# Queries and keys of the second layer's attention: three bfloat16 parts on 101 rows, or two float32r parts on 52 rows of a row half

## The chip, the cores and the metric

The kernel runs on one core of one Trainium2 chip. The metric is the device time of one execution in microseconds (us), the median over runs.

## The reference, cut to what matters

Two conditional attention layers in float32 follow each other, for 4 sequences of 512 tokens with 256 features. The first layer's attention has no token-by-token matrix. The second is ordinary softmax attention with 16 heads of 16 features:

```
xn = layernorm(x)
q  = (xn @ q_w + q_b).reshape(B, T, 16, 16);  k, v likewise
att = einsum('bnhl,bmhl->bnmh', q, k) + (1 - mask) * -1e6
att = softmax(att, axis=2)
y  = einsum('bnmh,bmhl->bnhl', att, v)
h  = silu(layernorm(y) * (1 + scale) + shift) @ out_w + out_b;   x = x + h
```

Scale and shift come from a conditioning vector. Every head of every sequence needs a 512 x 512 matrix of scores: 4 x 16 of them.

## The kernel before, in words

All data is in the core's on-chip memory; the five engines run hand-written programs that meet at semaphores. Layer 0 takes the first third of the time, layer 1 the rest. Layer 1 is written as `turn(pre, att_b, post)`, called five times: `turn(0, None, None)`, `turn(1, 0, None)`, `turn(2, 1, 0)`, `turn(3, 2, 1)` and `turn(None, 3, 2)`, and then `last_post`. In one turn the sequence `att_b` gets its attention while `pre` gets its norm, projections and splitting, and `post` its output norm, activation and output projection. A turn has 16 steps (`STEPS`): step s is group g = s // 4 of four heads and key tile m = s % 4 (128 keys).

**Exact products.** To multiply float32 queries and keys at the bfloat16 rate, each is written as a sum of three bfloat16 parts and six products of parts are stacked along the contraction: 6 x 16 = 96 rows, then 3 rows for the mask (as three parts) and 2 rows for the negated row maximum (as two parts). `q_stack` and `k_stack` hold these rows for each head. The parts of a feature tile f are made thus: `take_qk` (ScalarE, L563) writes `qk`; `first_part` (ScalarE, L571) rounds to the first part; `split` (GpSimd, L485) subtracts; `second_part` (ScalarE, L575) rounds the rest; `split` (L488) subtracts again, into the third part. `keep` (SyncE, L368) writes each part to its places of a scratch in HBM; `load_stack` (L376, L378) reads the stacked rows back, head by head. GpSimd runs in each turn `norm(3, post)`, `split(pre, 0)`, `plus_bias` (L478, L479: the residual's bias, 128 x 1024), `split(pre, 1)`, in that order.

**Two score matrices.** `maximum` computes queries by keys (tensor engine, L1336, 99 rows) into one of two banks of PSUM, from which VectorE takes the row maximum (L990). When a group of four heads is through, `split_max` (VectorE, L998 to L1000) makes two bfloat16 parts of the negated maxima, `turn_max` (L1349) transposes them on the tensor engine, `take_max_row` (ScalarE, L666) copies 8 x 512 numbers and `load_max` (SyncE, L387) puts them into `q_stack`. Then `scores` computes keys by queries with the maximum already subtracted (L1365, 101 rows) into one of three banks, `exponential` (ScalarE, L658) writes `probs`, and `weigh` (L1381) multiplies by the values: float32, four heads in four column strips of 32, 8 instructions. The maxima run six steps ahead of the scores.

**Order on the tensor engine.** In `turn` each step takes four heads hh: scores, maximum; after hh 0 the second half of the previous step's side work (`side(s - 1, 1)`); after hh 1 `weigh(s - 1)` and, in every fourth step, `turn_max`; after hh 2 `side(s, 0)`. Side work is one float32 half of 128 x 512 or two of 128 x 256 (L1191, L1205), or two transposes. It is placed by tables: projections of queries and keys at steps 3, 4, 7 and 8 (`PRE_AT`), values at 11 and 12, output projection at 9 and 10 (`OUT_AT`), transposes at 1, 2, 5 and 6. Below, the time from one `weigh` to the next is called an interval; a **heavy** interval holds both halves of a projection, a **light** one none. `scores` number u waits for the exponential of u - 3, `maximum` number i for the row maximum of i - 2. The queue is in order, so whoever waits holds up all behind it.

## Time and profile before

| | us |
|---|---|
| median of 3 runs (446.9 to 447.67) | 447.61 |
| the profiled execution: span from first to last instruction | 445.0 |
| its own time beside the span | not listed apart; the median of the runs is 2.6 above the span |
| busy in the span: tensor engine | 401.5 |
| VectorE | 330.9 |
| ScalarE | 243.0 |
| GpSimd | 89.8 |
| mean granted clock of the tensor engine, share of full | 0.973 |

Engines are called PE (tensor engine; PEld its weight loads), DVE (VectorE), ACT (ScalarE), POOL (GpSimd) and SP (SyncE). An instruction of PE is listed with its whole passage, so that the next one may start before it ends: what counts for the sum is from start to start, which the chain of waits shows. A float32 matmul is listed as two instructions, as is its weight load.

### The profile page before, as it was taken

To read this page: it belongs to the slowest core of one execution; us is meant where nothing else is said; L and a number is where in the kernel's file an instruction comes from. 1 tells how busy PE (TensorE), PEld (TensorE's weight loads), DVE (VectorE), ACT (ScalarE), POOL (GpSimd) and SP (SyncE) were. 2 spreads that over 40 slices of the span, in tenths; PEclk is the share of its full clock that TensorE was granted. 3 is DMA by queue.
4 is the path that set the end of the run, shared out by engine and by line. 5 is a ranking of instruction groups with operands and counts; after the bars stand their busy time and mean duration, and the time that the engine had idled before them with its cause. 6 is when DMAs were issued, how large, how long until landed. Compare 5 with 4: busy or idle time off the path is not lost.

```text
span 445.0 us, 6566 instructions
## 1 busy us (share of the span) xinstructions
PE 401.5 (90%) x1971; PEld 184.4 (41%) x1971; DVE 330.9 (74%) x709; ACT 243.0 (55%) x432; POOL 89.8 (20%) x82
## 2 busy tenths in 40 slices
PE   8198998989985899999988999998999998989986
PEld 4045647474473523433522334542343542233334
DVE  4955897989746798676778877788887777888223
ACT  1014253431543116777665787666788657667742
POOL 2950313113035101043101125101024300000000
PEclk9789899999997999999998999999999999999999
DMA  8910000000056401036611026632024552000101
GB/s 244 380 66 2 0 25 0 24 1 1 1 177 178 145 24 50 2 119 192 193 46 28 1 74 184 195 100 74 1 71 135 179 162 73 1 1 1 49 0 47
DMA packets 25768, 36.08 MB, mean 81 GB/s; under 512 B 2120, under 2 KB 21000, under 8 KB 25744
## 3 DMA queue, kind: packets, MB, share of 16 engines
q1 hardware_dynamic: 25744, 35.79, 25.7%
q8 instruction: 12, 0.20, 0.2%
q14 instruction: 12, 0.10, 0.1%
HBM read 20.96 MB, written 14.69 MB: 80 GB/s over the span
## 4 chain that ended last, share of the span: by engine, by line
PE 62%; DVE 20%; issue 7%; ACT 6%; POOL 3%; DMA 1%; SPq 0%; DVEq 0%; ACTq 0%; POOLq 0%
PE ps L1381 12%; PE ps L1205 12%; PE ps L1365 9%; PE ps L1336 9%; DVE row_max L990 8%; PE ps L1191 4%; PE ps L1199 3%; DVE stats L802 2%; PE ps L1176 2%; PE ps L1251 2%; ACT probs L658 2%; POOL rstd L473 2%; PE ps L1395 1%; DVE xn_in L825 1%; DVE xn_mid L825 1%
## 5 line engine op out<-in xcount | busy, mean ns | idle before, releaser
L990 DVE TENSOR_REDUCE row_max<-ps 128x1 f32<-128x512 f32 x256 | 167.5, 686 | 45.0 <-PE ps L1336 44.2
L658 ACT ACTIVATE probs<-ps 128x512 f32<-128x512 f32 x256 | 142.3, 595 | 64.0 <-PE ps L1365 63.3
L1336 PE MATMUL ps<-k_stack,q_stack 99*128 99x512 bf16 x256 | 98.5, 385 | 7.5 <-DVE row_max L990 5.7
L1365 PE MATMUL ps<-q_stack,k_stack 101*128 101x512 bf16 x256 | 96.5, 383 | 5.0 <-ACT probs L658 5.0
L1381 PE MATMUL ps<-probs,v 128*32 128x512 f32 x512 | 70.9, 612 | 0.0
L1365 PEld LDWEIGHTS ps<-q_stack,k_stack 101*128 101x128 bf16 x256 | 24.5, 97 | 66.2 <-ACT probs L658 36.2
L1336 PEld LDWEIGHTS ps<-k_stack,q_stack 99*128 99x128 bf16 x256 | 25.0, 98 | 55.7 <-DVE row_max L990 38.3
L471 POOL TENSOR_TENSOR var_eps<-mean_var,eps_col 128x4 f32<-128x4 f32 x15 | 3.0, 199 | 193.3 <-DVE mean_var L809 193.3
L1205 PE MATMUL ps<-w_out,tanh_h 128*128 128x256 f32 x128 | 30.6, 380 | 0.2
L1114 PE MATMUL ps<-zeros 128*128 128x512 bf16 x87 | 27.7, 416 | 1.2 <-DVE zeros L749 1.2
L1205 PE MATMUL ps<-w_qv,xn_t 128*128 128x512 f32 x64 | 28.8, 592 | 0.0
L485 POOL TENSOR_TENSOR qk_rest<-qk,qk_part 128x1024 f32<-128x1024 f32 x8 | 17.1, 2136 | 57.0 <-ACT qk_part L571 57.0
L1205 PEld LDWEIGHTS ps<-w_out,tanh_h 128*128 128x128 f32 x128 | 24.1, 190 | 6.7 <-DVE tanh_h L835 1.8
L582 ACT ACTIVATE probs<-probs,k_negmax 128x512 f32<-128x512 f32 x8 | 5.8, 722 | 37.9 <-DVE k_negmax L868 37.9
L1199 PE MATMUL ps<-xn_t,w_k 128*128 128x512 f32 x32 | 16.9, 678 | 9.5 <-DVE w_qv L766 9.5
L488 POOL TENSOR_TENSOR qk_part<-qk_rest,qk_part 128x1024 bf16<-128x1024 f32 x8 | 17.0, 2128 | 41.4 <-ACT qk_part L575 41.4
L1381 PEld LDWEIGHTS ps<-probs,v 128*32 128x32 f32 x512 | 11.2, 108 | 22.5 <-issue 18.4
L547 ACT COPY xn_t<-ps 128x512 f32<-128x512 f32 x16 | 8.9, 581 | 21.1 <-PE ps L1176 20.6
L563 ACT ACTIVATE qk<-ps,bias_col 128x512 f32<-128x512 f32 x16 | 11.0, 687 | 16.8 <-PE ps L1191 16.8
L479 POOL TENSOR_TENSOR x<-x,vec 128x1024 f32<-128x1024 f32 (+1 forms) x8 | 18.9, 2363 | 0.0
L1205 PE MATMUL ps<-w_v,xn_t 128*128 128x256 f32 x64 | 17.5, 397 | 0.8 <-ACT qk L563 0.8
L666 ACT COPY max_row<-ps 8x512 bf16<-8x512 bf16 x16 | 8.9, 559 | 16.4 <-PE ps L1349 16.4
(135 smaller groups left out, 519.0 us busy)
## 6 DMA issues: line engine op xcount, KB each, us to landing
scratch<-qk_part SPq DMA_DIRECT2D x16, 384.0 KB, 3.2
q_stack<-scratch SPq DMA_DIRECT2D x16, 384.0 KB
k_stack<-scratch SPq DMA_DIRECT2D x16, 384.0 KB
scratch<-qk_part SPq DMA_DIRECT2D x16, 256.0 KB, 2.5
scratch<-qk_part SPq DMA_DIRECT2D x16, 128.0 KB, 1.8
x<-in_x SPq DMA_DIRECT2D x1, 1536.0 KB, 13.6
out<-x SPq DMA_DIRECT2D x3, 512.0 KB, 3.2
mask_wide<-in_mask_BxSx_fk SPq DMA_DIRECT2D x4, 256.0 KB, 3.2
```

What stands on the lines that cost most here:

```text
L479: nc.gpsimd.tensor_tensor(tokens_of(b), tokens_of(b), bias_out[:, layer:layer + 1, :].to_broadcast([P, NT, D]), ALU.add).then_inc(plus_rea ...
L485: nc.gpsimd.tensor_tensor(qk_rest[:, f, :, :], qk[:, f, :, :], qk_part[:, 0, f, :, :], ALU.subtract).then_inc(rest_ready.sem, 1)
L488: nc.gpsimd.tensor_tensor(qk_part[:, 2, f, :, :], qk_rest[:, f, :, :], qk_part[:, 1, f, :, :], ALU.subtract).then_inc(part2_ready.sem, 1)
L658: nc.scalar.activation(probs[:, s % PROBS, hh, :], ps[:, SCORES + u % 3, :], ACT.Exp).then_inc(probs_ready.sem, 1)
L990: nc.vector.tensor_reduce(row_max[:, g, n, m:m + 1], ps[:, MAXIMA + i % 2, :], AX.X, ALU.max).then_inc(a_read.sem, 1)
L1114: mm(ps[:, bank, :], zeros[:, 0:P], zeros[:, :], start=True, stop=True)
L1191: last = mm(ps[:, bank, :], wt[:, half, o * P:(o + 1) * P], xn_t[1][:, half, :], start=(half == 0), stop=(half == KT - 1))
L1199: last = mm(ps[:, bank, :], wt[:, f, o * P:(o + 1) * P], xn_t[0][:, f, :], start=(f == 0), stop=(f == KT - 1))
L1205: last = mm(out_cols, left[:, f, n * P:(n + 1) * P], wt[:, f, 0:width], start=(f == 0), stop=(f == KT - 1))
L1336: mm(ps[:, MAXIMA + i % 2, :], q_stack[0:K_MAX, h, n * P:(n + 1) * P], k_stack[0:K_MAX, h, :], start=True, stop=True).then_inc(a_ps.sem, 1)
L1365: mm(ps[:, SCORES + u % 3, :], k_stack[0:K_EXP, g * HG + hh, m * P:(m + 1) * P], q_stack[0:K_EXP, g * HG + hh, :], start=True, stop=True). ...
L1381: last = mm(ps[32 * hh:32 * hh + 32, OUTPUT, :], v1[:, m, g * HG + hh, :], probs[:, s % PROBS, hh, :], start=(m == 0), stop=(m == NT - 1))
```

## The change: what it does, and the diff

Queries, keys, the mask's bias and the maxima are split into two parts: the first is rounded to float32r (a 4-byte format of the tensor engine), the second is the rest. Three products of parts are stacked: 3 x 16 = 48 rows, 2 for the mask, 2 for the maximum, 52 in all. The stacks are 4-byte, with an even head on partitions 0 to 51 and the odd one beside it on 64 to 115. `second_part` and the second subtraction of `split` go. The reduction negates, so `split_max` has two instructions. The transposes of the maxima and the row of maxima are float32. On the tensor engine scores come in pairs (even head, odd head), then maxima in pairs; `side(s - 1, 1)`, `weigh` and `turn_max` all stand between the two halves of a step, `side(s, 0)` behind the second half. `load_stack` has six DMAs in place of three. At set-up the mask's two parts are made by two instructions of GpSimd with one of ScalarE between them, in place of six of GpSimd.

```diff
-SPLIT = 6 * DH1
+HALF = 64
+SPLIT = 3 * DH1
-R_MAX = R_MASK + 3
+R_MAX = R_MASK + 2
-PLACES_Q = (slice(0, 3), slice(3, 5), slice(5, 6))
-PLACES_K = (slice(1, 6, 2), slice(2, 5, 2), slice(0, 1))
+PLACES_Q = (slice(0, 3, 2), slice(1, 2))
+PLACES_K = (slice(0, 2), slice(2, 3))
...
-        q_stack = sb("q_stack", [P, H1, T], BF16)
-        k_stack = sb("k_stack", [P, H1, T], BF16)
+        q_stack = sb("q_stack", [P, H1 // 2, T], F32R)
+        k_stack = sb("k_stack", [P, H1 // 2, T], F32R)
...
+        max_part = sb("max_part", [P, G, NT, 2 * HG])
+        max_row = sb("max_row", [2 * HG, G, T])
...
-        scratch = nc.dram_tensor("scratch", (KT, 2, SPLIT, P // DH1, T), BF16, kind="Internal").ap()
+        scratch = nc.dram_tensor("scratch", (KT, 2, SPLIT, P // DH1, T), F32, kind="Internal").ap()
...
             def load_stack(b, g):
...
-                for side, stack in enumerate((q_stack, k_stack)):
-                    sp.dma_start(stack[0:SPLIT, g * HG:(g + 1) * HG, :], scratch[f, side, :, h:h + HG, :]
+                pairs = slice(g * HG // 2, (g + 1) * HG // 2)
+                for odd in range(2):
+                    for side, stack in enumerate((q_stack, k_stack)):
+                        sp.dma_start(stack[HALF * odd:HALF * odd + SPLIT, pairs, :].bitcast(F32),
+                                     scratch[f, side, :, h + odd:h + HG:2, :]).then_inc(stack_loaded[g].sem, 16)
+                    r = HALF * odd + R_MASK
+                    sp.dma_start(k_stack[r:r + 2, pairs, :].bitcast(F32),
+                                 mask1_scratch[bass.ds(b, 1)].rearrange("a r t -> r a t").to_broadcast([2, HG // 2, T])
                                  ).then_inc(stack_loaded[g].sem, 16)
...
             def split(b, f):
 
                 pool.wait_ge(part0_ready.sem, part0_ready.at(b, f + 1))
-                nc.gpsimd.tensor_tensor(qk_rest[:, f, :, :], qk[:, f, :, :], qk_part[:, 0, f, :, :], ALU.subtract
-                                        ).then_inc(rest_ready.sem, 1)
-                pool.wait_ge(part1_ready.sem, part1_ready.at(b, f + 1))
-                nc.gpsimd.tensor_tensor(qk_part[:, 2, f, :, :], qk_rest[:, f, :, :], qk_part[:, 1, f, :, :], ALU.subtract
-                                        ).then_inc(part2_ready.sem, 1)
+                nc.gpsimd.tensor_tensor(qk_part[:, 1, f, :, :], qk[:, f, :, :], qk_part[:, 0, f, :, :], ALU.subtract
+                                        ).then_inc(part1_ready.sem, 1)
...
             def take_qk(b, f, side, bank):
...
+                if side == 0 and not first(b):
+                    act.wait_ge(part1_ready.sem, part1_ready.at(b - 1, f + 1))
...
             def first_part(b, f):
...
-                nc.scalar.copy(qk_part[:, 0, f, :, :], qk[:, f, :, :]).then_inc(part0_ready.sem, 1)
-
-            def second_part(b, f):
-                act.wait_ge(rest_ready.sem, rest_ready.at(b, f + 1))
-                nc.scalar.copy(qk_part[:, 1, f, :, :], qk_rest[:, f, :, :]).then_inc(part1_ready.sem, 1)
+                nc.scalar.copy(qk_part[:, 0, f, :, :].bitcast(F32R), qk[:, f, :, :]).then_inc(part0_ready.sem, 1)
...
+                act.wait_ge(s_mask_bias, 1)
+                nc.scalar.copy(mask1_part[:, 0, :].bitcast(F32R), mask1_bias).then_inc(s_mask_hi, 1)
...
-                nc.scalar.copy(max_row[:, g, :], ps[0:2 * HG, TURNED, 0:T // 2].bitcast(BF16)
-                                      ).then_inc(max_row_ready.sem, 1)
+                nc.scalar.copy(max_row[:, g, :], ps[0:2 * HG, TURNED, :]).then_inc(max_row_ready.sem, 1)
...
-                nc.vector.tensor_reduce(row_max[:, g, n, m:m + 1], ps[:, MAXIMA + i % 2, :], AX.X, ALU.max
+                nc.vector.tensor_reduce(neg_max[:, g, n, head:head + 1], ps[:, MAXIMA + i % 2, :], AX.X, ALU.max, negate=True
                                         ).then_inc(a_read.sem, 1)
...
-                step(nc.vector.tensor_scalar(max_part[:, g, :, 0, :], row_max[:, g, :, :], -1.0, None, ALU.mult))
-                step(nc.vector.tensor_tensor(max_rest[:, g, :, :], row_max[:, g, :, :], max_part[:, g, :, 0, :], ALU.add))
-                nc.vector.tensor_scalar(max_part[:, g, :, 1, :], max_rest[:, g, :, :], -1.0, None, ALU.mult
+                step(nc.vector.tensor_copy(parts[:, :, :, 0, :].bitcast(F32R), by_side))
+                nc.vector.tensor_tensor(parts[:, :, :, 1, :], by_side, parts[:, :, :, 0, :], ALU.subtract
...
+                n, head = 2 * (m % 2) + j // 2, g * HG + 2 * (m // 2) + j % 2
+                rows, q = slice(HALF * (head % 2), HALF * (head % 2) + K_MAX), head // 2
...
-                mm(ps[:, MAXIMA + i % 2, :], q_stack[0:K_MAX, h, n * P:(n + 1) * P], k_stack[0:K_MAX, h, :],
+                mm(ps[:, MAXIMA + i % 2, :], q_stack[rows, q, n * P:(n + 1) * P], k_stack[rows, q, :],
                    start=True, stop=True).then_inc(a_ps.sem, 1)
...
-                    last = nc.tensor.transpose(ps[0:2 * HG, TURNED, n * P // 2:(n + 1) * P // 2].bitcast(BF16),
-                                               max_part[:, g, n, :, :].rearrange("p a h -> p (a h)"), ident_bf[:, :])
+                    last = nc.tensor.transpose(ps[0:2 * HG, TURNED, n * P:(n + 1) * P], max_part[:, g, n, :], ident)
...
-                mm(ps[:, SCORES + u % 3, :], k_stack[0:K_EXP, g * HG + hh, m * P:(m + 1) * P], q_stack[0:K_EXP, g * HG + hh, :],
+                rows, q = slice(HALF * (hh % 2), HALF * (hh % 2) + K_EXP), (g * HG + hh) // 2
+                mm(ps[:, SCORES + u % 3, :], k_stack[rows, q, m * P:(m + 1) * P], q_stack[rows, q, :],
                    start=True, stop=True).then_inc(s_ps.sem, 1)
...
-                    for hh in range(HG):
+                    for two in range(2):
                         if att_b is not None:
-                            scores(att_b, s, hh)
+                            scores(att_b, s, 2 * two)
+                            scores(att_b, s, 2 * two + 1)
                         if b is not None:
-                            maximum(b, g, m, hh)
+                            maximum(b, g, m, 2 * two)
+                            maximum(b, g, m, 2 * two + 1)
                             if att_b is None:
-                                keep_warm(1, 2)
+                                keep_warm(2, 2)
...
-                        if hh == 0:
+                        if two == 0:
                             side(pre, post, s - 1, 1)
...
-                        if hh == 1:
 
                             if att_b is not None and s >= 1:
                                 weigh(att_b, s - 1)
...
-                        if hh == 2:
+                        else:
                             side(pre, post, s, 0)
```

## Rows read from the trace of the kernel before

**Rows 1.** Windows of turns: us; PE, PEld, DVE, ACT, POOL busy; PEclk; DMA

```profile
162.00:228.00 66.00, 63.88 (x327) 23.34 (x325) 51.36 (x105) 44.73 (x81) 12.20 (x8) 1.00 0.32 98
...
299.50:369.50 70.00, 66.29 (x353) 27.36 (x354) 57.24 (x120) 49.98 (x91) 13.42 (x10) 1.00 0.32 99
369.50:428.00 58.50, 53.93 (x301) 18.63 (x303) 37.58 (x80) 43.30 (x84) 1.22 (x2) 1.00 0.08 24
```

**Rows 2.** Chain of waits in time, one heavy interval: start us, us, what

```profile
353.99 1.00 PE ps L1381 x8
354.99 0.32 PE ps L1365
355.31 0.22 PE ps L1336
355.53 0.86 PE ps L1205 x4
356.39 0.22 PE ps L1365
...
358.57 0.99 PE ps L1381 x8
```

**Rows 3.** Groups of instructions by line and form: busy, mean ns, idle before

```profile
L990 DVE TENSOR_REDUCE row_max<-ps 128x1 f32<-128x512 f32 x256 | 167.5, 686 | 45.0 <-PE ps L1336 44.2
...
L1336 PE MATMUL ps<-k_stack,q_stack 99*128 99x512 bf16 x256 | 98.5, 385 | 7.5 <-DVE row_max L990 5.7
L1365 PE MATMUL ps<-q_stack,k_stack 101*128 101x512 bf16 x256 | 96.5, 383 | 5.0 <-ACT probs L658 5.0
L1381 PE MATMUL ps<-probs,v 128*32 128x512 f32 x512 | 70.9, 612 | 0.0
...
L1336 PEld LDWEIGHTS ps<-k_stack,q_stack 99*128 99x128 bf16 x256 | 25.0, 98 | 55.7 <-DVE row_max L990 38.3 <-issue 9.1
```

**Rows 4.** Windows of single intervals: one heavy, two light

```profile
284.07:288.65 4.58, 4.58 (x26) 2.38 (x25) 3.39 (x6) 2.52 (x6) 2.13 (x1) 1.00 0.53 175
293.66:296.97 3.31, 3.18 (x18) 0.77 (x17) 2.75 (x7) 2.34 (x5) 0.00 (x0) 1.00 0.01 2
296.97:300.48 3.51, 3.38 (x22) 1.05 (x21) 3.23 (x7) 2.21 (x6) 0.00 (x0) 1.00 0.02 7
```

**Rows 5.** Timeline of VectorE, end of the first turn: start us, us, engine

```profile
156.96 4.87 DVE L990 TENSOR_REDUCE row_max<-ps 128x1 f32<-128x512 f32 x8
```

**Rows 6.** Chain of waits, transposes of maxima (L1349), of outputs (L1395)

```profile
350.21 0.20 PE ps L1349 x4
...
362.71 0.44 PE ps L1395 x4
```

**Rows 7.** Groups of instructions, the splitting of the maxima

```profile
L998 DVE TENSOR_SCALAR max_part<-row_max 128x16 bf16<-128x16 f32 x16 | 3.3, 203 | 0.4
```

**Rows 8.** Chain of waits, the middle of turn(3, 2, 1)

```profile
335.60 1.03 ACT qk_part L575
...
339.81 0.98 DVE tanh_h L835
340.79 1.00 issue
```

**Rows 9.** Timeline, VectorE and GpSimd, 269 to 274 us

```profile
269.09 2.37 POOL L479 TENSOR_TENSOR x<-x,vec 128x1024 f32 x1
...
269.96 2.04 DVE L835 SCALAR_TENSOR_TENSOR tanh_h<-tanh_h,half_h 128x512 f32<-128x512 f32 x1
...
273.13 0.68 DVE L835 SCALAR_TENSOR_TENSOR tanh_h<-tanh_h,half_h 128x512 f32<-128x512 f32 x1
```

**Rows 10.** Windows around a fall of the clock in turn(2, 1, 0)

```profile
237.50:241.50 4.00, 2.68 (x15) 1.10 (x12) 3.66 (x10) 2.08 (x4) 1.01 (x1) 1.00 0.00 0
241.50:245.50 4.00, 4.00 (x20) 1.38 (x19) 2.09 (x7) 1.48 (x3) 0.00 (x0) 0.57 0.00 0
```

**Rows 11.** DMA issues by form: KB each

```profile
q_stack<-scratch SPq DMA_DIRECT2D x16, 384.0 KB
```

More of the change, by code:

```diff
@@ L219, in build @@
         part0_ready = counted("part0_ready", KT)
[L220 removed]
         part1_ready = counted("part1_ready", KT)
[L222 to L224 removed]
+        part_kept = [counted(f"part_kept{f}", 4 * 16) for f in range(KT)]
+        stack_loaded = [counted(f"stack_loaded{g}", 6 * 16) for g in range(G)]
         v_ps = counted("v_ps", 2)
@@ L360, in keep @@
             def keep(b, f, part):
-                ready = (part0_ready, part1_ready, part2_ready)[part]
+                ready = (part0_ready, part1_ready)[part]
                 for side, places in enumerate((PLACES_Q[part], PLACES_K[part])):
-                    to = scratch[f, side].rearrange("(j l) h t -> (l h) j t", j=6)[:, places, :]
-                    n = len(range(*places.indices(6)))
+                    to = scratch[f, side].rearrange("(j l) h t -> (l h) j t", j=3)[:, places, :]
+                    n = len(range(*places.indices(3)))
                     if side == 0:
@@ L636, in both @@
                 a_half(b + 1, 1)
-                if early:
-                    second_part(0, 0)
             layer0(act, stage_a, both)
@@ L702, in read_side @@
                             first_part(pre, k // 2)
-                    seconds = FIRST_SECOND_PART if first(pre) else SECOND_PART
-                    if s in seconds:
-                        second_part(pre, seconds[s])
             def turn(pre, att_b, post, beside=lambda s: None):
```

83 lines of the change are left out of this document (32 added, 51 removed).

## The prediction

> **What bounds the kernel now.** The 447.61 us are the median; the profiled execution has a span of 445.0 us, and I work on that span and add the 2.6 us between the two at the end. Read first the windows of the turns [rows 1]: in each of the turns with attention the tensor engine is busy 92 to 97% of the time, VectorE 64 to 82%, ScalarE 68 to 74%. The tensor engine leads, but a busy share by modelled passages flatters it, so read next the chain of waits inside one heavy interval [rows 2]. There the chain never leaves the tensor engine: weigh about 0.99, a score behind it 0.32, seven more score or maximum matmuls at 0.22, two side halves at 0.86. Sum: 0.99 + 0.32 + 7 x 0.22 + 2 x 0.86 = 4.57, and the window of such an interval measures 4.58 [rows 4]. I count 24 heavy intervals: 6 in turn(1, 0), 8 each in the two full turns, 2 in the last.
>
> Light intervals are different. Their work on the tensor engine is 2.85 us by the same rows, yet they take 3.31, or 3.51 where a transpose of maxima falls in [rows 4]. VectorE's four row maxima follow each other at 4.87 / 8 = 0.61 us [rows 5], so 2.44 us of the 3.31 is theirs, and the rest is that only two banks hold maxima: VectorE empties both while weigh runs and then waits the 0.385 us passage of the next maximum [rows 3]. So only in the heavy intervals does cheaper tensor work convert into time one for one.
>
> **The pair, the central term.** The change replaces two matmuls in a row (2 x 0.22 = 0.44) by an even and an odd head side by side. Call p what a pair takes. No row shows a float32r matmul, nor two row halves at work. Lower bound: one bfloat16 matmul, 0.22 [rows 2]. For the other side there are two rows. Four float32 transposes move 512 columns in 0.44 where four bfloat16 ones take 0.20 [rows 6]: 4-byte data passing once still took twice the time, so a pair may cost 0.44. And a full float32 matmul takes 0.86 [rows 2], the far end. The nearest evidence that strips overlap is weigh: four heads of float32 in four strips take 0.99, where one such matmul takes 0.86 [rows 2], a factor 1.15. I take one pass at the bfloat16 rate and this factor: p = 0.25. By the Trainium skill, FP8 and Floating Point Precision, section TensorE Precision Notes, true float32 needs four passes and the reduced-precision read of 4 bytes is a format of its own. The trace's 0.86 against 0.22 agrees with four passes; that float32r is one pass at full rate no row shows.
>
> **Changes of array mode.** This term speaks against the change. Today the array leaves its full mode only for weigh, and the score behind it costs 0.32 in place of 0.22 [rows 2]: 0.10 for a change. In a heavy interval side work, full height, now stands between pairs in half height: pair to side twice, and side to pair once, are three more changes; the one into weigh was there. I take 0.10 each, bounds 0 and 0.2 (a change that hides nothing of the 0.098 weight load [rows 3] nor of the rest). The Trainium skill's TensorEngine Tiling, Key Properties, says that changing the mode drains the engine. Waiting out a whole passage would be 0.385 - 0.22 = 0.16 a change, and the sum below would be 24 x 3 x 0.06 = 4 us later.
>
> **The two banks of maxima.** The second maximum of a pair waits for the row maximum before the last one. Let the first maximum of the pair before side(s, 0) start at X. VectorE starts on it at X + 0.43, ends at X + 1.04, ends the second at X + 1.65; the second maximum of the next pair can thus start at X + 1.70. The tensor engine is there at about X + 0.25 + 0.10 + 0.86 + 0.10 + 0.25 = X + 1.56: a new stall of 0.14. Queued behind it are side(s - 1, 1) and weigh, and ScalarE behind those.
>
> **Heavy interval after:** 4 x 0.25 + 1.72 + 0.99 + 0.10 (into the pair behind weigh) + 0.30 + 0.14 = 4.25 against 4.57: -0.32, times 24 = **-7.7 us**.
>
> **Light interval after:** weigh starts at X + 1.70 + 0.32 = 2.02, ends at 3.01, and a score pair of 0.25 brings the next maximum to X + 3.26, against 3.31. About 24 of them run at this rhythm: **-1.2 us**. The six last ones have no maxima and stay.
>
> **Transposes of maxima.** 16 times 0.44 in place of 0.20 [rows 6], plus part of a mode change behind them, say 0.06: 16 x 0.30 = **+4.8 us** (3.8 to 5.4). The negating reduction makes split_max two instructions for three, 0.2 us less [rows 7] 16 times, half of it on the path: **-1.4 us**. ScalarE's copy of 8 x 512 numbers is of the same length, now 4-byte; it has over a step of slack.
>
> **Splitting.** ScalarE's second_part stood on the chain of the full turns, 1.03 us [rows 8]: -2.1 for two. GpSimd no longer waits for it, so plus_bias runs right behind the first subtraction, some 6 us earlier. Before, it fell on VectorE's first silu: 2.04 us where the second takes 0.68 [rows 9], and the chain shows 0.98 there and another 0.98 to 1.00 unaccounted [rows 8]. -1.36 x 2 = -2.7. Together **-4.8 us** (0 to -6).
>
> **Norm of the next sequence,** steps 0 to 2: the transposes of xn now stand behind all four maxima of a step and find their input ready more often: **-1 us** (0 to -4). **First turn:** two maxima, two warming matmuls, 12 pairs; the warming pair delays the next maximum past its 0.61: **+0.8 us**.
>
> **At nothing:** the bytes through the scratch stay (48 rows x 2 KB against 96 x 1 KB: 384 KB an issue [rows 11]); six issues for three delay SyncE by about a microsecond, and loads are due several steps ahead. If that cover is gone the first maximum of a group waits in the queue, 1 us for each of 16 groups at most. The mask's parts now wait for ScalarE at the end of the first stage; the next mask load goes out later but is used later still.
>
> **Sum:** -7.7 - 1.2 + 4.8 - 1.4 - 4.8 - 1.0 + 0.8 = -10.5; 445.0 - 10.5 + 2.6 = **437 us**. With the good ends (p = 0.22, changes free: heavy 4.10, -11.3; light -2; transposes +3.8; -2.7; -5.5; -4) it is -21.7: 426, a little less if VectorE's other work fits better.
>
> **Rivals.**
> - **The pair does not overlap (p = 0.44),** because the halves take turns or because 4-byte columns go at half rate. For it speak the transposes [rows 6]; against it weigh. This is the case where the change doesn't do what it says. Its place is the heavy interval: 1.76 + 1.72 + 1.09 + 0.30 = 4.87, +0.30 x 24 = +7.2; light ones +0.14 x 24 = +3.4; with the remaining terms (-1.6) +9.0: **457 us, slower**. It decides from p = 0.36 on, where heavy intervals break even. With changes at 0.2 it is 464.
> - **The clock falls.** At 241.5 the granted clock is 0.57 for 4 us after 4 us in which the tensor engine was busy only 2.68 [rows 10]: lower level, 1.2 GHz, for most of it. Light intervals will now hold 4 x 0.22 + 0.86 = 1.74 of streaming in 3.26. Running an interval low would add weigh's 0.9 and pairs' 1.0, less the slack, some 1.3 us; if half of the light 28 do, +18: **455 us**. Against: from 370 on the clock stayed at 1.00 with 92% modelled busy [rows 1].
> - **It goes better:** all at its good ends, **426 us** or below.
> - **float32r at the full float32 price (0.86 a pair):** +2.0 in 24 heavy, +1.2 in 28 light ones: about 520 us.
>
> **How the numbers follow.** My case 0.47, better 0.13, no overlap 0.22, clock 0.10, full price 0.04, terms that cancel to nothing 0.04. A measurement can tell about 0.2% (0.9 us) from no change. Faster: 0.47 + 0.13, and nothing of the others, 0.60; same 0.07, which takes in edges of my case and the clock's; slower 0.33. Range: 423 (the better case, a little beyond) to 460 (no overlap with changes at just over 0.1); outside are the full price, the tail of no overlap and an even better overlap. The likeliest case's own range is 426 to 445.
>
> **What would show it.** Right: in a heavy interval the chain has two scores starting within 0.1 us of each other, pairs at 0.25, and the interval near 4.25; weigh to weigh in light ones 3.2 to 3.3; silu at 0.68 twice; L1349's four at 0.44. Wrong: scores 0.22 or more apart within a pair, side work starting over 0.2 late, granted clock below 0.95, or the waits list with maxima waiting on VectorE longer in total by more than 5 us.

## The result, and the profile after

The changed kernel takes 472.65 us, the median of four runs (469.26 to 474.62), against 447.25 (446.75 to 447.67) for the kernel before in the same call: ratio 1.0565, 95% interval 1.0533 to 1.0596. It is slower by 5.6%. The profiled execution has a span of 472.8 us where the one before had 445.0, so 27.8 us are to be found. (Runs that were disturbed are left out of the ratios below and not of the medians.)

The page of the changed kernel, its first, fourth and fifth parts:

```profile
PE 423.9 (90%) x1971; PEld 197.1 (42%) x1971; DVE 331.5 (70%) x692; ACT 233.6 (49%) x425; POOL 71.8 (15%) x70
...
PE 69%; DVE 17%; issue 5%; ACT 5%; DMA 2%; POOL 2%; SPq 1%; DVEq 0%; ACTq 0%; POOLq 0%
...
L974 DVE TENSOR_REDUCE neg_max<-ps 128x1 f32<-128x512 f32 x256 | 167.4, 685 | 65.8 <-PE ps L1321 65.0
...
L1321 PE MATMUL ps<-k_stack,q_stack 50*128 50x512 f32 x256 | 82.9, 457 | 8.8 <-DVE neg_max L974 6.6
L1350 PE MATMUL ps<-q_stack,k_stack 52*128 52x512 f32 x256 | 77.6, 510 | 11.6 <-ACT probs L646 10.3
...
L1350 PEld LDWEIGHTS ps<-q_stack,k_stack 52*128 52x128 f32 x256 | 30.4, 190 | 89.2 <-ACT probs L646 44.3
```

Against [rows 3]: the maxima's matmuls (L1321, before L1336) are busy for 82.9 us in place of 98.5 and the scores (L1350, before L1365) for 77.6 in place of 96.5, so the halves do overlap. But a weight load takes 190 ns where it took 98, and VectorE's reductions, as long as before, now stand idle 65.8 us in front of them in place of 45.0: the tensor engine brings the maxima later.

**Where the time went.** Cut at the first `weigh` of each turn, the windows of the kernel before (us; PE, PEld, DVE, ACT, POOL busy; PEclk; DMA):

```profile
171.23:233.07 61.84, 59.09 (x311) 22.11 (x311) 45.72 (x90) 43.46 (x80) 12.20 (x8) 1.00 0.32 97
233.07:304.50 71.43, 67.79 (x353) 27.63 (x352) 57.07 (x119) 49.84 (x90) 13.42 (x10) 0.98 0.32 97
304.50:374.43 69.93, 66.19 (x353) 27.22 (x353) 57.10 (x119) 49.93 (x91) 13.42 (x10) 1.00 0.32 99
374.43:425.90 51.47, 47.90 (x271) 17.09 (x271) 34.31 (x75) 37.81 (x72) 1.22 (x2) 1.00 0.07 20
```

and those of the changed kernel, cut at the same instructions:

```profile
175.44:240.96 65.52, 60.69 (x311) 24.16 (x310) 45.36 (x81) 40.73 (x77) 8.30 (x6) 1.00 0.36 91
240.96:317.07 76.11, 72.99 (x353) 29.94 (x352) 56.30 (x115) 47.53 (x88) 9.63 (x8) 0.95 0.39 94
317.07:396.40 79.33, 76.53 (x354) 30.72 (x353) 56.32 (x114) 47.29 (x88) 9.63 (x8) 0.88 0.35 87
396.40:453.73 57.33, 50.89 (x272) 20.36 (x270) 34.44 (x72) 37.76 (x73) 1.22 (x2) 1.00 0.09 19
```

The first `weigh` comes 4.2 us later; the turns add 3.7, 4.7, 9.4 and 5.9; behind the last cut both have 19.1 us. No turn became shorter, and turn(3, 2, 1), as much work as turn(2, 1, 0), lost most, at a granted clock of 0.88.

**A heavy interval** in the chain of waits of the changed kernel (start us, us, what), the counterpart of [rows 2]:

```profile
365.43 0.99 PE ps L1366 x8
366.42 0.43 PE ps L1350 x2
366.85 0.23 PE ps L1321 x2
367.08 1.06 PE ps L1190 x4
368.14 0.43 PE ps L1350 x2
368.57 0.39 PE ps L1321 x2
368.96 1.06 PE ps L1190 x4
```

`weigh` (L1366) 0.99 as before. Four half-height matmuls take 0.66 and then 0.82, where four full ones took 0.98 behind `weigh` and 0.88 elsewhere. And the unchanged side work (L1190) takes 1.06 in place of 0.86, twice. Sum 0.99 + 0.66 + 1.06 + 0.82 + 1.06 = 4.59, against 4.57 before and 4.25 forecast. Read by terms: four pairs at 0.25, sides 1.72, `weigh` 0.99, and 0.88 beside them, which is 0.16 in each of the two fours, 0.20 in each side half behind halves, and 0.16 more in the second four, the wait for the banks of maxima. All that the pairs save goes into what stands around them.

**A light interval**, first by the chain of waits (start us, us, what), then some lines of the tensor engine's timeline (with the idle time before):

```profile
400.59 1.00 PE ps L1366 x8
401.58 0.43 PE ps L1350 x2
402.01 0.28 PE ps L1321 x2
402.30 1.29 DVE neg_max L974 x2
...
403.63 0.50 PE ps L1321
```

```profile
401.85 0.40 PE L1321 MATMUL ps<-k_stack,q_stack 50*128 50x512 f32 x2
402.70 0.50 PE L1350 MATMUL ps<-q_stack,k_stack 52*128 52x512 f32 x1 [0.21 <-ACT probs L646]
403.13 1.01 PE L1321 MATMUL ps<-k_stack,q_stack 50*128 50x512 f32 x2
```

Two maxima start together at 401.85. VectorE needs 1.29 us for both, and only then can the last maximum start, at 403.63, with `weigh` behind it at 404.06. The timeline also shows a score that waits 0.21 us for the exponential that empties its bank. That wait is not in the chain: it is over before VectorE is done, so it costs nothing here. `weigh` to `weigh` is 3.54 us in place of 3.31, and 4.07 in place of 3.51 where a transpose of maxima falls in.

**The clock**: windows of the changed kernel around a fall in turn(3, 2, 1), where the kernel before had none:

```profile
312.80:317.00 4.20, 2.87 (x17) 1.13 (x16) 2.16 (x4) 2.74 (x7) 0.00 (x0) 0.90 0.38 93
317.00:322.60 5.60, 4.95 (x21) 1.87 (x20) 4.53 (x14) 3.64 (x8) 0.11 (x1) 0.77 0.49 81
322.60:328.50 5.90, 5.90 (x22) 2.04 (x20) 4.60 (x13) 2.16 (x5) 1.10 (x2) 0.53 0.00 0
328.50:335.30 6.80, 6.80 (x25) 2.43 (x24) 3.31 (x6) 3.22 (x6) 0.00 (x0) 0.50 0.01 2
```

After 4.2 us with 2.87 busy the engine runs for some 18 us mostly at the lower level, 1.2 GHz, though it is modelled busy nearly all the while; the next 6.6 us show 0.64. Among its turns with attention the kernel before had one such fall, of 4 us [rows 10].

**A transfer**, once, in turn(1, 0), by the chain of waits:

```profile
218.49 4.20 DMA q_stack<-max_row
...
222.73 0.50 PE ps L1350
```

The maxima's rows of a group land 4.2 us after their issue, while the DMA engines are busy 0.95 of the time, and the scores wait: that interval takes 5.74 us in place of 4.58. That they stand behind the next stack's loads is argued from the order of the issues, not shown.

### The profile page after: what moved, and what is told of

It reads as the page before. It is cut to its first block, busy times and chain, and to the rows that moved or that the text cites. A ratio compares the mean times of both kernels' runs of the same rounds, so it can differ in the third digit from the quotient of the medians.

```text
span 472.8 us, 6563 instructions
## 1 busy us (share of the span) xinstructions
PE 423.9 (90%) x1971; PEld 197.1 (42%) x1971; DVE 331.5 (70%) x692; ACT 233.6 (49%) x425; POOL 71.8 (15%) x70
## 4 chain that ended last, share of the span: by engine, by line
PE 69%; DVE 17%; issue 5%; ACT 5%; DMA 2%; POOL 2%; SPq 1%; DVEq 0%; ACTq 0%; POOLq 0%
PE ps L1366 13%; PE ps L1190 13%; PE ps L1350 10%; PE ps L1321 9%; DVE neg_max L974 7%; PE ps L1176 6%; PE ps L1184 3%; PE ps L1161 2%; PE ps L1334 2%; PE ps L1099 2%; DVE stats L785 2%; PE ps L1236 2%; PE ps L1169 2%; PE ps L1380 1%; ACT probs L646 1%
## 5 line engine op out<-in xcount | busy, mean ns | idle before, releaser
L974 DVE TENSOR_REDUCE neg_max<-ps 128x1 f32<-128x512 f32 x256 | 167.4, 685 | 65.8 <-PE ps L1321 65.0
L646 ACT ACTIVATE probs<-ps 128x512 f32<-128x512 f32 x256 | 139.4, 596 | 84.6 <-PE ps L1350 84.6
L1321 PE MATMUL ps<-k_stack,q_stack 50*128 50x512 f32 x256 | 82.9, 457 | 8.8 <-DVE neg_max L974 6.6
L1350 PE MATMUL ps<-q_stack,k_stack 52*128 52x512 f32 x256 | 77.6, 510 | 11.6 <-ACT probs L646 10.3
L1366 PE MATMUL ps<-probs,v 128*32 128x512 f32 x512 | 74.3, 644 | 0.0
L1350 PEld LDWEIGHTS ps<-q_stack,k_stack 52*128 52x128 f32 x256 | 30.4, 190 | 89.2 <-ACT probs L646 44.3
L1321 PEld LDWEIGHTS ps<-k_stack,q_stack 50*128 50x128 f32 x256 | 38.2, 195 | 34.9 <-DVE neg_max L974 29.4
L1190 PE MATMUL ps<-w_out,tanh_h 128*128 128x256 f32 x128 | 31.9, 391 | 0.2
L478 POOL TENSOR_TENSOR qk_part<-qk,qk_part 128x1024 f32<-128x1024 f32 x8 | 18.9, 2368 | 85.8 <-ACT qk_part L563 85.8
L1190 PE MATMUL ps<-w_qv,xn_t 128*128 128x512 f32 x64 | 28.8, 592 | 0.0
L1099 PE MATMUL ps<-zeros 128*128 128x512 bf16 x87 | 26.0, 427 | 1.2 <-DVE zeros L733 1.2
L1190 PEld LDWEIGHTS ps<-w_out,tanh_h 128*128 128x128 f32 x128 | 23.2, 190 | 8.6 <-issue 4.0
L654 ACT COPY max_row<-ps 8x512 f32<-8x512 f32 x16 | 8.9, 559 | 20.7 <-PE ps L1334 20.7
L1176 PE MATMUL ps<-xn_t,w_q 128*128 128x512 f32 x32 | 18.4, 662 | 0.5 <-ACT xn_t L537 0.5
L1366 PEld LDWEIGHTS ps<-probs,v 128*32 128x32 f32 x512 | 10.6, 109 | 19.4 <-issue 10.8
L1190 PE MATMUL ps<-w_v,xn_t 128*128 128x256 f32 x64 | 18.0, 403 | 0.8 <-ACT qk L555 0.8
```

What stands on the lines that cost most here:

```text
L478: nc.gpsimd.tensor_tensor(qk_part[:, 1, f, :, :], qk[:, f, :, :], qk_part[:, 0, f, :, :], ALU.subtract).then_inc(part1_ready.sem, 1)
L646: nc.scalar.activation(probs[:, s % PROBS, hh, :], ps[:, SCORES + u % 3, :], ACT.Exp).then_inc(probs_ready.sem, 1)
L974: nc.vector.tensor_reduce(neg_max[:, g, n, head:head + 1], ps[:, MAXIMA + i % 2, :], AX.X, ALU.max, negate=True).then_inc(a_read.sem, 1)
L1099: mm(ps[:, bank, :], zeros[:, 0:P], zeros[:, :], start=True, stop=True)
L1176: last = mm(ps[:, bank, :], wt[:, half, o * P:(o + 1) * P], xn_t[1][:, half, :], start=(half == 0), stop=(half == KT - 1))
L1190: last = mm(out_cols, left[:, f, n * P:(n + 1) * P], wt[:, f, 0:width], start=(f == 0), stop=(f == KT - 1))
```

## The experiments

**The forms by themselves.** A program with bare streams on the tensor engine: 12 matmuls of one form back to back, then five times four of one form followed by one full-height float32 matmul (as half of the side work) or by four float32 strips (as half of `weigh`).

> Computes nothing of the reference: bare streams of 512-column matmuls on the tensor engine, measured start to start. Theory A (the two row halves do overlap, but a float32r weight load of 0.19 us is not hidden when the array changes its mode): float32r on full rows 0.22 each as bfloat16, float32r in alternating halves about 0.17 each (0.34 a pair), bfloat16 in alternating halves about 0.11 to 0.13 each; four in halves followed by a full-height float32 matmul (0.86) take 0.15 to 0.2 longer than their sum, four on full rows take none. Rival B (float32r itself is slower than bfloat16): float32r on full rows 0.3 to 0.44 each, and no extra at the change of mode.

Its timeline, the five streams and then one period with a side half for full bfloat16, bfloat16 halves, full float32r and float32r halves (start us, us):

```profile
7.07 2.75 PE L65 MATMUL ps<-qb 128*128 128x512 bf16 x12
9.76 1.47 PE L68 MATMUL ps<-qb 52*128 52x512 bf16 x12
11.15 3.02 PE L71 MATMUL ps<-qr 128*128 128x512 f32 x12
14.10 1.66 PE L74 MATMUL ps<-qr 52*128 52x512 f32 x12
15.60 2.90 PE L77 MATMUL ps<-qr 52*128 52x512 f32 x12
...
21.88 1.03 PE L65 MATMUL ps<-qb 128*128 128x512 bf16 x4
...
23.61 1.03 PE L65 MATMUL ps<-qb 128*128 128x512 bf16 x4
...
27.14 0.61 PE L68 MATMUL ps<-qb 52*128 52x512 bf16 x4
27.68 1.13 PE L80 MATMUL ps<-q 128*128 128x512 f32 x2
28.74 0.60 PE L68 MATMUL ps<-qb 52*128 52x512 bf16 x4
...
34.61 1.49 PE L71 MATMUL ps<-qr 128*128 128x512 f32 x4
...
36.40 1.49 PE L71 MATMUL ps<-qr 128*128 128x512 f32 x4
...
44.04 0.73 PE L74 MATMUL ps<-qr 52*128 52x512 f32 x4
44.70 1.13 PE L80 MATMUL ps<-q 128*128 128x512 f32 x2
45.76 0.73 PE L74 MATMUL ps<-qr 52*128 52x512 f32 x4
```

From the start of one stream to the next: 2.69 for twelve full bfloat16 matmuls (0.224 each), 2.95 full float32r (0.246), 1.50 float32r in alternate halves (14.10 to 15.60: 0.125 each, a pair 0.25). All in one half (L77) they cost full price again. So float32r goes at nearly the bfloat16 rate and the halves overlap: p = 0.25 is right. But a period of four and a side half is 45.76 - 44.04 = 1.72 in halves and 23.61 - 21.88 = 1.73 full: the four take 0.66 instead of 0.50, and the float32 matmul behind them 1.06 instead of 0.86. That is the heavy interval, with nothing else running. The two other periods say what it hangs on. Full-height float32r takes 1.79, no more than its parts (0.98 + 0.86), so the type alone brings no extra. Halves in bfloat16 take 1.60: the side half behind them is again 1.06, and the four take 0.54 where a stream would give 0.46. The 0.20 on the way out of the halves is thus the half height's; on the way in, the halves cost 0.08 in bfloat16 and 0.16 in float32r. (One float32 matmul of L80 stands in the trace as two instructions.)

**The order alone.** The kernel before, in bfloat16, with two scores, two maxima in a row; side work, `weigh` and the transposes of the maxima move as in the change:

```diff
-                    for hh in range(HG):
+                    for two in range(2):
                         if att_b is not None:
-                            scores(att_b, s, hh)
+                            scores(att_b, s, 2 * two)
+                            scores(att_b, s, 2 * two + 1)
                         if b is not None:
-                            maximum(b, g, m, hh)
+                            maximum(b, g, m, 2 * two)
+                            maximum(b, g, m, 2 * two + 1)
...
```

> The kernel before with only the tensor engine's order of the change: scores in pairs, maxima in pairs, side work, weigh and the transposes of maxima moved as in the change; bfloat16, full rows. Theory A (order costs little where the tensor engine binds, and the loss is the array's mode and weight loads): 447 to 453 us, light intervals 3.3 to 3.4, heavy 4.57. Rival C (the pairing of maxima on two banks is the cause): 457 us or more, light intervals 3.5 or more, and the first maxima before 170 us take 3 us longer.

456.41 us, ratio 1.0179 (1.0111 to 1.0247), span 454.6. In the profiled execution the order alone costs 9.6 us, 2.2 of them ahead of the first `weigh`; it has a fall of the clock of its own in the last turn (0.72 from 398 to 404 us) and none where the kernel before has one. Heavy intervals stay (4.56), light ones take 3.52 and 3.73 where they took 3.31 and 3.51: the 0.2 of the changed kernel's light intervals is there in bfloat16 too. And the wait is the same: from the first maximum to the last one that VectorE holds back it is 1.76 us here (384.88 to 386.64) and 1.78 in the changed kernel, and no score waits there.

**The halves alone.** The changed kernel with the order of before, an even and an odd head alternating between scores and maxima (the diff above, reversed):

> The changed kernel with the order on the tensor engine of the kernel before (score, maximum, score, maximum, side work after the first and the third head). Rival C (pairing is the cause): 450 to 460 us. Theory A (modes and weight loads are the cause): 468 to 480 us, since there are as many changes of mode and fewer overlaps of an even with an odd head.

504.64 us, ratio 1.1299 (1.1223 to 1.1375), above both forecasts. Heavy intervals take 5.11: in this order the halves are entered and left three times each in an interval where the changed kernel enters and leaves them twice. And both full turns start with 23 us at a granted clock of 0.51 and 0.52. The order costs in bfloat16, but in halves it is needed.

**The transposes alone.** The changed kernel with the parts of the maxima in bfloat16 (they are then no longer as exact), so that L1334 is the bfloat16 transpose of before (its identity matrix in bfloat16 is among what the cut leaves out):

```diff
-        max_part = sb("max_part", [P, G, NT, 2 * HG])
+        max_part = sb("max_part", [P, G, NT, 2 * HG], BF16)
...
-                    last = nc.tensor.transpose(ps[0:2 * HG, TURNED, n * P:(n + 1) * P], max_part[:, g, n, :], ident)
+                    last = nc.tensor.transpose(ps[0:2 * HG, TURNED, n * P // 2:(n + 1) * P // 2].bitcast(BF16), max_part[:, g, n, :], ident_bf[:, :])
...
```

> The changed kernel with the maxima's two parts in bfloat16 up to their copy by ScalarE, so that the transposes are the ones of before. The transposes took 0.53 us more of their interval after and 0.20 before; 16 of them: theory A expects 5 us less, 467 us, and the float32 rounding by VectorE that took up to 0.89 us unchanged. If the light intervals are set by VectorE instead, nothing changes, 471 us or more.

466.13 us, ratio 1.0401 (1.0356 to 1.0447), span 464.8. The intervals with a transpose go from 4.07 to 3.75, -0.32 each, about 5 us for 16. The rest of the 8 us of span is not the transposes': the fall in turn(3, 2, 1) is missing here (intervals of 4.56, 4.33, 4.11, 4.92 where the changed kernel has 5.60, 5.88, 6.76, 6.62), another one came in the last turn, and the wait for the maxima's transfer grew (that interval takes 7.55 in place of 5.74).

**More work for the clock.** The changed kernel with each maximum computed twice in the first five steps of a turn with attention:

```diff
+                for _ in range(times - 1):
+                    mm(ps[:, MAXIMA + i % 2, :], q_stack[rows, q, n * P:(n + 1) * P], k_stack[rows, q, :], start=True, stop=True)
...
+                            times = 2 if att_b is not None and s < 5 else 1
```

> The changed kernel with every maximum matmul of steps 0 to 4 issued twice, in the turns with attention: more work for the tensor engine (about 16 x 0.17 to 0.22 us a turn if on the path, up to 10 us in all) at the place where the granted clock fell. Theory D (the sparser array lets the clock fall, and that costs about 10 us in two turns): the falls between 241 and 257 and between 316 and 338 us shorten or vanish, mean clock 0.965 or more, time 463 to 470 in place of 472.7. If the clock does not depend on that: 475 to 482.

477.88 us, ratio 1.068 (1.0621 to 1.0739). The profiled execution is the longest of the four (483.45, mean granted clock 0.943). Its fall behind the start of turn(3, 2, 1) stays, though it is shorter (intervals of 6.47, 5.92, 4.90, 5.39), and new ones appear in the last turn. The three others took 475.16 to 478.5 with a mean clock of 0.964 to 0.971, where the changed kernel has 0.946 to 0.963: so with the added matmuls the mean clock did rise, as theory D says, but the time did not fall. Nothing was won.

**Fewer changes of mode.** The changed kernel with both halves of the side work behind each other, except for the side work of steps 1 and 2:

```diff
                         if two == 0:
-                            side(pre, post, s - 1, 1)
+                            if s - 1 in SPLIT_SIDE:
+                                side(pre, post, s - 1, 1)
...
                         else:
                             side(pre, post, s, 0)
+                            if s not in SPLIT_SIDE:
+                                side(pre, post, s, 1)
```

> The changed kernel with the two halves of the side work together behind the second half of a step (but for the transposes of steps 1 and 2), so that a heavy interval changes the array's mode three times in place of five. Theory A (changes of mode give back what the pairs save): heavy intervals fall from 4.60 to about 4.25 us, light ones stay at 3.54, time 472.7 - 24 x 0.35 = 464 us. Rival (heavy intervals are bound by waits for VectorE): 4.5 or more, 470 us or more.

Plain heavy intervals fall from 4.59 to 4.25, as expected: 0.99 + 0.67 + 1.91 + 0.68. Half of the gain is one change fewer behind the halves (0.20), the other half the wait for the banks of maxima (0.16), which now passes during the longer side work. The time does not follow: 475.21 us, from 466.14 to 478.72 over the four runs, so that no ratio can be given. The profiled one has a granted clock of 0.925 against 0.946, and its first `weigh` comes only at 181.01. But the clock is not all of it: only 8 of the 24 heavy intervals are at 4.25. Those that also hold transposes of the outputs stay at 5.02 or rise to 6.07, and two more in each full turn rise from 4.76 and 5.11 to 5.07 and 5.65, where VectorE's other work (0.68 a piece) comes before the maxima. The eight of turn(3, 2, 1) sum to 39.6 us, against 39.8 in a turn of the changed kernel's order without a fall (the last run below).

**And another order.** In addition to that: one maximum, two scores, one maximum, the odd head's maximum first:

```diff
+                        if b is not None:
+                            maximum(b, g, m, 2 * two)
                         if att_b is not None:
                             scores(att_b, s, 2 * two)
                             scores(att_b, s, 2 * two + 1)
                         if b is not None:
-                            maximum(b, g, m, 2 * two)
                             maximum(b, g, m, 2 * two + 1)
```

> The one before with the order maximum, score, score, maximum in each half of a step, the odd head's maximum first, so that neighbours lie in different halves and the second maximum no longer waits behind the first for VectorE with nothing between. Theory A with the stall of the two banks (C in part): light intervals fall from 3.54 to 3.0 to 3.2, heavy ones stay at 4.25, time about 452 to 456, if the clock does not fall further. If the light intervals are not set by the banks: as the one before.

461.79 us, ratio 1.0352 (1.0295 to 1.0409), some 6 us above the forecast. Light intervals are back at 3.30, not at the 3.0 to 3.2 expected, those with a transpose 3.83 to 4.0, plain heavy ones stay at 4.25. The two scores still stand side by side here, so it was not their banks that held the light intervals. What went is the pair of scores between `weigh` and the first maximum: in a light interval the last maximum starts 1.87 us behind the first, `weigh` at 2.30 and the next first maximum at 3.30, right behind `weigh`, where the changed kernel has 1.78, 2.21 and 3.54. The chain of a heavy one:

```profile
346.74 0.99 PE ps L1367 x8
347.74 0.43 PE ps L1322
348.17 0.24 PE ps L1351 x2
...
348.41 1.92 PE ps L1191 x8
350.33 0.66 PE ps L1322 x2
```

Both side halves take 1.92 together, 2 x 0.86 and one change of 0.20, and each four 0.66 or 0.67: 0.99 + 0.67 + 1.92 + 0.66 is 4.25.

**The good part of the order, in the kernel before.** The second and third interval of turn(2, 1, 0), where [rows 10] has its fall, were shorter in the run with the order alone, 4.36 and 3.95 against 5.47 and 4.94. So: the kernel before with the pairs' order in steps 1 and 2 of the three turns that prepare a sequence beside attention.

```diff
+                    if att_b is not None and pre is not None and s in PAIRED:
+                        for two in range(2):
+                            scores(att_b, s, 2 * two)
+                            scores(att_b, s, 2 * two + 1)
...
+                        continue
```

> The kernel before (bfloat16, 101 rows) with the change's order on the tensor engine in steps 1 and 2 of the full turns alone. In the run with the change's order everywhere intervals 16 and 17 of turn(2, 1, 0) took 4.36 and 3.96 us against 5.47 and 4.94 before, with no fall of the clock: expected 1 to 4 us less than before, 443 to 446.

445.07 us over ten runs against 446.99, ratio 0.9941 (0.9899 to 0.9982): a little faster than both kernels, by 0.6%, which is clear of the noise but small. The fall at 242 is gone; the two intervals are 4.36 and 3.79.

**All amendments together.** The changed kernel with joined sides, the order of four and the bfloat16 parts of the maxima.

> The changed kernel with the three amendments together: both halves of the side work behind each other, the order maximum, two scores, maximum, and the maxima's parts in bfloat16 so that their transposes are. Theory A (the changes of mode, the order and the float32 transposes are separate costs that add): the 8 intervals with a transpose fall from 3.8 to 4.0 to about 3.5, heavy ones stay 4.25, and the time is 461.8 less 5 to 7: 455 to 457 us, ratio 1.02. Rival (the clock takes what is saved, as between joining alone and the changed kernel): the mean granted clock is 0.94 or less and the time stays at 460 to 465.

Ratio 1.0155 (1.0075 to 1.0235), from runs of 451.54 and 455.18 us; the two others took 465.59, the profiled one, and 1157.75. By the ratio some 453 us, a little below the 455 expected; some of the intervals with a transpose of maxima fell from 3.83 to 3.51, others stayed at 3.98. So the costs roughly add. Yet freed of them the version is still slower than the kernel before. Only the 8 plain heavy intervals are at 4.25; those with transposes of the outputs or with VectorE's other work take back what these gain (5.84 for 5.39, 5.42 for 5.01, 4.83 for 4.58). The eight of turn(3, 2, 1) sum to 38.6 us against 39.6 before, and 1.0 a turn is what the missing second rounding gave the changed kernel by itself, so that little or nothing is left for the packing. In this profiled execution turns (2, 1, 0) and (3, 2, 1) take 71.2 and 69.4 us, as before (71.4 and 69.9); what is lost lies ahead of the first `weigh` (10.8 us) and in the last turn (8.2), both at a low clock. How the two shorter runs lose their 5 to 9 us was not profiled.

**The clock under bursts.** The tensor engine alone: bursts of about 2 us, each followed by a wait for a ScalarE copy.

> This program computes nothing of the reference. On the tensor engine alone it runs bursts of about 2 us of matmuls (8 full-height bfloat16, 8 full-height float32r, 16 in alternate row halves bfloat16, 16 in alternate row halves float32r), each burst followed by a wait for one ScalarE copy (128 columns in the first half of the program, 768 in the second), 12 bursts of each kind, with 36 full-height bfloat16 matmuls back to back ahead of each kind. Theory C (matmuls in row halves count for less, so the clock falls sooner under them): with one of the two gaps the granted clock stays at 1.00 in the full-height kinds and falls towards 0.5 in the kinds in row halves. Rival D (the form doesn't matter, only how long the engine stands still): all four kinds of one gap show the same granted clock, 1.00 at the short gap and below 0.8 at the long one or 1.00 at both.

At the longer gap of this run, 0.92 us between bursts of 1.9 to 2.1, the windows of all four kinds show a granted clock of 1.00. No form falls, so this separates nothing. The same with longer gaps:

> This program computes nothing of the reference. As the one with bursts and waits before, with longer gaps: bursts of about 2 us (8 full-height bfloat16, 16 float32r in alternate row halves, 2 sets of 4 float32 strips), each followed by a wait for one ScalarE copy of 2048 columns (first half of the program, about 2.0 us) or of 3072 (second half, about 3.0 us), 10 bursts of each kind, 36 full-height bfloat16 matmuls ahead of each kind. If the granted clock depends on how long the engine stands still, it falls in all kinds of a gap alike, at the longer gap at the latest, since 4 us with 2.68 busy came just ahead of a fall in the kernel before; if the row halves or the strips count for less, they fall at the shorter gap and the full-height kind does not; if nothing falls even at 3 us of gap, the gaps alone do not explain the falls in the kernels and the cause of the falls stays open.

Windows of the later part of each kind at the shorter copy, gaps of 2.0 us: full bfloat16, float32r in halves, float32 strips:

```profile
30.00:60.00 30.00, 18.06 (x57) 5.84 (x55) 0.00 (x0) 11.38 (x6) 0.00 (x0) 0.75 0.00 1
80.00:120.00 40.00, 26.38 (x112) 17.50 (x112) 0.00 (x0) 13.00 (x7) 0.00 (x0) 0.50 0.00 0
150.00:170.00 20.00, 11.97 (x68) 2.00 (x64) 0.00 (x0) 7.59 (x4) 0.00 (x0) 0.66 0.00 1
```

At the longer copy, gaps of 2.85 us, the three show 0.71, 0.50 and 0.63. With these gaps every kind falls, where none did with 0.92 us. But the full-height kind climbs back: a burst of 3.59 us at the lower level (37.91) is followed by one of 1.90 (43.50). The float32r halves stay at 3.78 us a burst for eight bursts in a row, at the same gap. Both plain theories are too simple: in this program the longer gap goes with the fall, and the float32r halves do not come back. (The busy shares, 60% and 66%, are swollen by the lower level itself and say nothing here.)

**Half-height warming in the kernel.** The changed kernel with the warming matmuls (L1099) of the first turn, and of the first two steps with attention, on 50 rows:

```diff
+            def warm_low(count, bank):
+                for _ in range(count):
+                    mm(ps[:, bank, :], zeros[0:K_MAX, 0:P], zeros[0:K_MAX, :], start=True, stop=True)
...
-                                keep_warm(2, 2)
+                                warm_low(2, 2)
...
```

> The changed kernel, with the two warming matmuls of a half step in the first turn, and of the first two steps with attention, on rows 0 to 49 of the array instead of all 128: as long as before, without the two changes of mode. If those changes are what the first turn lost, the first weigh starts near 174 us instead of 175.4 and everything behind it moves with it: -1 to -1.5 us, ratio about 1.054. If the order (two maxima in a row on two banks) is what it lost, the first weigh stays at 175 to 175.5 and so does the time, 472.

483.76 us, ratio 1.0791 (1.0696 to 1.0885), and neither of the two: the first `weigh` comes at 180.84. From 140 to 158 us the granted clock is 0.50, with 15.84 busy, where the changed kernel has 0.85 with 14.40. The window behind it, of this run and of the changed kernel:

```profile
158.00:176.00 18.00, 16.88 (x55) 8.23 (x53) 11.85 (x20) 1.46 (x4) 0.00 (x0) 0.69 0.13 26
```

```profile
158.00:176.00 18.00, 16.77 (x60) 5.58 (x58) 15.65 (x34) 5.03 (x10) 0.61 (x2) 0.91 0.26 46
```

As busy, and the clock is 0.69 in place of 0.91. That alone proves little: the profiled executions with joined sides and with all amendments, whose warming is full height, have 0.67 and 0.69 in this window, and their first `weigh` at 181.01 and 181.99. What speaks against warming on 50 rows is that all four executions are long, 480.51 to 489.22 where the changed kernel has 469.26 to 474.62. It is likely, not shown, that the rows are the reason. The run is useful a second time: it happens to have no fall in turn(3, 2, 1), which then takes 72.92 us (323.12 to 396.04) in place of 79.33. So the falls there cost the changed kernel 6.4 us. Turn(2, 1, 0) holds the same work (in the run with the order alone the two take 71.66 and 71.74); against 72.92 its 76.11 in the changed kernel lost 3.2.

## Why the prediction was wrong, point by point

Forecast were 437 us and faster; it is 472.65 and slower, outside the range. The account of the 27.8 us, each term from a run above: order 9.6; transposes 16 x 0.32 = 5.1; clock in the two full turns 6.4 + 3.2 = 9.6; first turn beyond the order's share 2.0 (it holds some of the transposes and changes of mode, and a clock of 0.88 and 0.84 from 158 to 170 us where the kernel before has 1.00); one transfer 1.2; the middle of the turns -1.9. That is 25.6. Some 2 us I have not assigned; the terms overlap, and how the falls of the clock divide is only as good as two profiled executions.

- **What bounds the kernel**: right. Heavy intervals are the tensor engine's, light ones the banks'.
- **The pair, 0.25**: right, 0.25 in a stream. The rival in which it doesn't overlap is false.
- **Changes of array mode: the step that failed**, in "I take 0.10 each, bounds 0 and 0.2". With 1.00 for pairs, 1.72 for sides, 0.99 for `weigh` and 0.16 for the banks, the four changes of a heavy interval take 4.59 - 3.87 = 0.72, so 0.18 each, near the upper bound: 0.16 into the halves and 0.20 out of them to a side half. The row I took it from [rows 2] was a full-height score behind `weigh`'s strips. By the Trainium skill, TensorEngine Tiling (Array Packing), Key Properties, the engine drains when the mode changes. I had put 0.16 to that rule, from the rows, and set it aside; the trace's 0.16 and 0.20 agree with it in size. The interval stayed at +0.02 in place of -0.32: **8 us of the error**. The program of bare streams shows the same 0.16 and 0.20 with nothing else running, and joining the sides took one 0.20 out of the interval, so the term and not the interval's model was off.
- **The two banks of maxima, 0.14**: right in size, 0.16: the second four takes 0.82 where the first takes 0.66.
- **Light intervals**, -0.05 forecast, +0.23 found: the second failed step, and again mostly the changes. The ring of the two banks of maxima was the right one to follow. From the first maximum X the forecast had the last one at X + 1.70, `weigh` at X + 2.02 and the next maximum at X + 3.26; measured are X + 1.78, X + 2.21 and X + 3.54. The last maximum to `weigh` takes 0.43 in place of 0.32, the pair behind `weigh` 0.34 in place of 0.25: the light sum had no change of mode in it at all. With the order alone, in bfloat16, the same ring gives 3.52. Over 28 such intervals it is 6 us in place of -1.2.
- **Transposes**, +4.8 forecast, +5.1: right. They cost 4.07 - 3.54 = 0.53 an interval against 0.20. The -1.4 for the shorter splitting of the maxima (by its own numbers it should have been -1.6) did not show: its rounding (L984) takes 0.17 us in 10 of 16 cases but 0.87 to 0.89 in the 6 in which it starts during GpSimd's subtraction (L478), and then it ends 0.03 us or so after that.
- **Splitting and silu**, -4.8 forecast. The mechanism is right: the two intervals that held the wait go from 5.22 to 4.71 and from 5.47 to 5.02 in each full turn, -1.9 in all; but the two ahead of them went from 3.37 to 3.91 and 3.58 to 4.44. With the order alone they are 3.74 and 3.95, so 0.37 of each is the order's, and 0.32 of the second is the float32 transposes'; the cause of the remaining 0.17 of each is open.
- **Norm of the next sequence**, -1 forecast, about nothing found: in turn(1, 0) the first interval goes from 5.05 to 4.39 and the second from 3.57 to 4.43.
- **First turn**, +0.8 forecast, +4.2 found. Full-height warming between half-height maxima is two more changes per half step, and two maxima in a row find both banks full: 2.2 of it is there in bfloat16 too.
- **Transfers at nothing**: right for 15 groups, wrong for one, at 1.2 us, a little over the bound of 1 us that was given.
- **The clock rival** had a chance of 0.10 and a price of 18 us; it came, at about 9.6 in the two full turns, and not in the light intervals but behind the waits at a turn's start, as in [rows 10].

What the forecast should have said beside its sum: a heavy interval breaks even at just under 0.18 a change, inside the bounds it gave and next to the 0.16 that it had worked out and set aside.

## What to carry to other kernels

Count the changes of array mode before counting what packed matmuls save: here two packed pairs between full-height work saved 0.38 us and gave back 0.36, and only grouping more packed work, or more full-height work, behind one change left a gain. Count them in every kind of interval, also in those that another engine seems to set. Whenever an order is changed to suit one engine, follow every ring of banks that the reordered instructions turn in, and ask which wait ends last: here the score's wait stood in the timeline, and the maxima's wait for VectorE was the one that counted. An interval that got shorter by itself says little about the kernel: 8 of 24 became as short as was hoped, and the others took it back. And a change that leaves the tensor engine less to do, or other things to do, behind a wait can meet a lower clock there: read the granted clock behind every wait, in several executions.

## What the runs showed of the hardware that was not expected

- Four half-height float32r matmuls of 512 columns behind full-height work take 0.66 us in place of 0.50, and a full-height float32 matmul behind them 1.06 in place of 0.86 (1.72 us a period). With bfloat16 halves it is 0.54 in place of 0.46, and again 1.06 (1.60 a period). Full-height float32r between the same float32 matmuls costs nothing extra (1.79 against 1.84).
- float32r at full height takes 0.246 us for 512 columns, bfloat16 0.224; its weight loads 184 to 190 ns against 94 to 98, which in a stream of halves stays hidden (0.125 each).
- A rounding of 128x16 numbers to float32r on VectorE takes 0.17 us, and 0.87 to 0.89 when it starts while GpSimd runs a subtraction of 128x1024 numbers (6 of 16 cases of the changed kernel).
- The granted clock stays at 1.00 with bursts of about 2 us and gaps of 0.92 us, in every form. With gaps of 2.0 us it averages 0.75 under full-height bfloat16, 0.66 under strips and 0.50 under float32r halves; with 2.85 us 0.71, 0.63 and 0.50. Whether the half height or the type keeps it down in the last is open, since the longer gaps were not run with bfloat16 halves nor with full-height float32r.
